# A written order for the first five convolution runs, and what VectorE makes in them

## The chip, the cores and the metric

The kernel runs on the 8 cores of one Trainium2 chip. Each core has a matrix engine (TensorE, PE in the profile), VectorE (DVE), ScalarE (ACT), GpSimd (POOL) and SyncE (SP), which issues the transfers. Two cores share one image, each making half of the output channels. The metric is the device time of the slowest core, in microseconds.

## What is computed

The input is 4 images of 64 x 64 pixels with 128 channels. Layer 0 is a gated residual block: two 3 x 3 convolutions, a gate, a causal attention over the 4096 pixels, a projection. Layer 1 is a linear attention and a mixture of experts over normalised tokens. Cut to what matters:

```python
c1 = conv_same(elu(x), W1, b1)              # 128 -> 128 channels
c2 = conv_same(c1, W2, b2)                  # 128 -> 256
a, b = split(c2, 2)
c3 = a * sigmoid(b)
q, k, v = c3 @ Wq + bq, c3 @ Wk + bk, c3 @ Wv + bv
probs = masked_softmax(q @ k.T / scale)     # strictly causal
x = x + c3 + tile(probs @ v, 8) @ W3 + b3
t = x.reshape(4, 4096, 128)
z = layernorm(t); t = t + (z @ z.T) @ z
t = t + expert_ffn(layernorm(t))
```

## The kernel before

Each core holds its image with channels on the partitions. The rows of the image are cut into 8 groups of 8 rows (512 pixels). A convolution of one group is a **run**: ("c1", g) for the first, ("c2b", g) and ("c2a", g) for the two halves of the second. A run is 12 chunks of 3 matmuls, 36 in all. The x direction is done with transformed inputs and weights ("forms"): four combinations of neighbouring columns, so that two output columns cost four products where six stood. Each number is split into a high and a low float32r part; a chunk multiplies high by high, high by low and low by high.

For group g of x the steps are: `load` (SP), `exp_x` (ACT), `elu` (DVE), `forms_x` (DVE for the first four groups, POOL after), `high_x` (ACT, rounds into `xp` or, for group 1, `cp`), `low_x` (DVE, subtracts). A run's first six chunks (the "sum" forms) fill one bank, the last six (the "own" forms) the other. `copy_m` (ACT) copies the sum bank to `mc`, `add_m` (POOL) makes sum and difference of its halves in `ms`, `pixels` (DVE) adds the own bank, `ms` and the bias. For c1 the result `crow` gets `forms_c` (POOL, only group 2 on DVE), `high_c` (ACT) and `low_c` (DVE) into `cp`, the input of the second convolution. For c2b and c2a follow `tanh` (ACT and DVE) and `gate` (POOL), which writes `c3`. There are two banks for all runs, `cbank`, taken in turn: the sum chunks of a run wait for `copy_m` of the run before, its own chunks for the `pixels` of the run before.

The weights have the same steps: W1 and W2 are loaded raw, `make_weights` forms two combinations (three operations; W1's on DVE, W2's on POOL), ACT makes the high parts `w1s[:, 0]` and `w2s[:, 0]`, DVE the low ones.

The order is one list, `plan()`. `attention_steps` orders the attention; `conv_steps` puts the steps of the convolution behind chunks by fixed distances (`COPY_LATER`, `FC_LATER` and others); the two are merged by due times (`SLACK`, `MARGIN`). Every engine walks this list and issues only its own steps, in the list's order, each behind semaphores. So where a step stands in the list sets its place in the queue of its engine, and nothing else. The runs come as c1 0, c1 1, c1 2, c2b 0, c2a 0, c1 3, c2b 1, c2a 1, c1 4 and so on: c2b g needs the first convolution of group g + 1. Behind nine chunks of c1 3 stands `qkv` 0, the first q and k product, which waits for gate 0 and for `ready`, the last of the setup (on DVE: W3 summed over the heads, two scales and biases `hb`).

Of the kernel before, what the change touches and what calls it, by code (L numbers as in the profile page):

```python
# [192 lines left out]

def conv_steps():
# [8 lines left out]
    out = [[("load", 0), ("load", 1), ("small_in",), ("exp_x", 0), ("exp_x", 1), ("w1_sums",), ("elu", 0),  # L203
            ("forms_x", 0), ("w1_own",), ("w1_low",), ("high_x", 0), ("low_x", 0), ("load", 2), ("exp_x", 2),
            ("w2",), ("elu", 1), ("forms_x", 1)]]
# [1668 lines left out]
```

## Time and profile before

| | us |
|---|---|
| median of 3 runs (399.23 to 400.96) | 400.93 |
| the profiled execution | 400.35 |
| its span, core 7 | 398.4 |
| spans of the other cores | 393.0 to 397.2 |
| PE busy (share of the span) | 344.1 (86%) |
| DVE | 270.5 (68%) |
| ACT | 161.2 (40%) |
| POOL | 131.1 (33%) |

A span runs from the first to the last instruction of a core. The rows further down are of core 7, whose span is the longest. A number in a timeline is the recorded start and length of an instruction, or of several alike in a row.

### The profile page before, as it was taken

What the parts mean: (1) busy time and instruction counts of PE and PEld (TensorE: products, weight loads), DVE (VectorE), ACT (ScalarE), POOL (GpSimd) and SP (SyncE); (2) the same over time, 40 slices, a digit from 0 to 9 for tenths busy, and PEclk for the clock granted to TensorE, in tenths of its full rate; (3) what the DMA queues carried; (4) which work ended last, traced back from release to release, by engine and by line L of the source; (5) the groups of instructions that cost most, each with busy time, mean ns of one, the idle gap of its engine ahead of it and who ended that gap; (6) DMA issues with size and microseconds to landing.
All of it is one profiled execution on the core that took longest, in us unless ns stands there. A gap on an engine that the chain in (4) does not pass through costs nothing. (4 is left out here: it accounts for less than half of the span.)

```text
span 398.4 us, 6378 instructions; the slowest of 8 cores (393.0 to 398.4 us)
## 1 busy us (share of the span) xinstructions
PE 344.1 (86%) x2364; PEld 254.1 (64%) x2364; DVE 270.5 (68%) x624; ACT 161.2 (40%) x273; POOL 131.1 (33%) x149
## 2 busy tenths in 40 slices
PE   4656798797899999997998998999988886698995
PEld 1556798797797887785876664655533685376322
DVE  4999956694776977756867968989831348673023
ACT  2443424241414433433434544556577327722001
POOL 5464476876673353330230121110210027400000
PEclk9668699998989999998999999999999999889998
DMA  7610100300000000000000006917900079619902
GB/s 181 181 41 2 34 33 2 86 0 0 2 2 0 29 0 28 0 2 27 2 1 28 0 2 174 317 63 221 331 3 2 3 213 321 239 52 322 338 30 107
DMA packets 8031, 34.03 MB, mean 85 GB/s; under 512 B 1344, under 2 KB 1984, under 8 KB 4800
## 3 DMA queue, kind: packets, MB, share of 16 engines
q1 hardware_dynamic: 8000, 33.62, 26.6%
q8 instruction: 19, 0.31, 0.3%
q14 instruction: 12, 0.10, 0.1%
HBM read 32.57 MB, written 1.05 MB: 84 GB/s over the span
## 5 line engine op out<-in xcount | busy, mean ns | idle before, releaser
L1381 DVE TENSOR_REDUCE mpart<-ps 128x1 f32<-128x512 f32 (+2 forms) x144 | 86.2, 637 | 24.8 <-PE ps L791 23.8
L1148 ACT ACTIVATE ex<-ps 128x512 f32<-128x512 f32 (+1 forms) x136 | 75.0, 586 | 69.2 <-PE ps L813 52.3
L718 PE MATMUL ps<-cp,w2s 128*128 128x256 f32 (+1 forms) x576 | 93.7, 301 | 3.8 <-issue 2.5
L718 PEld LDWEIGHTS ps<-cp,w2s 128*128 128x128 f32 x576 | 83.9, 202 | 11.0 <-issue 6.3
L813 PE MATMUL ps<-qm,kst 128*128 128x512 f32 (+2 forms) x144 | 52.9, 400 | 4.8 <-DVE kst L1362 2.6
L791 PE MATMUL ps<-kst,qst 128*128 128x512 f32 (+2 forms) x144 | 56.0, 408 | 0.7 <-DVE kst L1362 0.6
L718 PE MATMUL ps<-xp,w1s 128*128 128x256 f32 (+1 forms) x252 | 40.9, 315 | 7.7 <-DVE xp L1314 7.0
L718 PEld LDWEIGHTS ps<-xp,w1s 128*128 128x128 f32 x252 | 37.0, 213 | 12.7 <-issue 7.6
L843 PE MATMUL ps<-ex,vs 128*17 128x512 f32 (+2 forms) x288 | 38.4, 562 | 2.9 <-ACT ex L1148 2.9
L813 PEld LDWEIGHTS ps<-qm,kst 128*128 128x128 f32 x144 | 26.2, 190 | 19.3 <-ACT ex L1148 8.5
L791 PEld LDWEIGHTS ps<-kst,qst 128*128 128x128 f32 x144 | 27.1, 193 | 15.1 <-ACT ex L1148 7.7
L1743 POOL TENSOR_SCALAR rs<-mv 128x4 f32<-128x4 f32 x8 | 1.8, 227 | 96.0 <-issue 83.0
L1718 POOL TENSOR_TENSOR p<-p 128x256 f32<-128x256 f32 x24 | 19.9, 827 | 37.2 <-ACT p L1116 37.2
L1116 ACT ACTIVATE p<-ps 128x512 f32<-128x512 f32 x24 | 14.3, 595 | 42.8 <-PE ps L718 42.8
L1719 POOL TENSOR_TENSOR p<-p 128x256 f32<-128x256 f32 x24 | 20.2, 844 | 0.0
L1336 DVE SCALAR_TENSOR_TENSOR p<-ps,cols,p 128x512 f32<-128x512 f32 x16 | 12.0, 748 | 11.5 <-PE ps L718 4.2
L1730 POOL TENSOR_TENSOR c<-p 128x512 f32<-128x512 f32 x8 | 10.5, 1307 | 26.2 <-DVE p L1336 26.2
L420 POOL TENSOR_TENSOR z2t<-T 128x512 f32<-128x512 f32 x7 | 8.1, 1158 | 24.6 <-DVE T L1331 16.7
L843 PEld LDWEIGHTS ps<-ex,vs 128*17 128x17 f32 x288 | 5.0, 95 | 12.8 <-ACT ex L1148 7.7
L1416 DVE TENSOR_TENSOR xn<-ps,xn 128x512 f32<-128x512 f32 x8 | 5.5, 685 | 11.2 <-PE ps L868 11.1
L1314 DVE TENSOR_TENSOR xp<-zt,xp 128x1280 fp32r<-128x1280 f32 (+1 forms) x7 | 11.7, 1675 | 1.9 <-ACT xp L1107 1.9
L1178 ACT ACTIVATE z<-T,rs 128x128 f32<-128x128 f32 x25 | 10.5, 483 | 6.1 <-DVE rs L1537 6.1
(203 smaller groups left out, 564.7 us busy)
## 6 DMA issues: line engine op xcount, KB each, us to landing
wa<-in_f SPq DMA_DIRECT2D x11, 1024.0 KB, 13.7
late<-in_f SPq DMA_DIRECT2D x6, 1024.0 KB, 15.1
xn<-in_x_nat SPq DMA_DIRECT2D x8, 256.0 KB, 3.9
zt<-in_f SPq DMA_DIRECT2D x2, 1024.0 KB, 8.1
T<-in_f SPq DMA_DIRECT2D x2, 1024.0 KB, 7.6
z<-in_f SPq DMA_DIRECT2D x2, 1024.0 KB, 10.8
xi<-in_x_cm SPq DMA_DIRECT2D x6, 320.0 KB, 3.0
T<-in_w SPq DMA_DIRECT2D x1, 1152.0 KB, 10.5
```

The costliest lines, as they stand in the source:

```text
L718: mm = pe.matmul(acc[:, a, dst, :], w[:, wi, dy, form, lo:lo + C], x[:, xi_, src, form, :], start=(m == wi == xi_ == 0), stop=(m >= HALF - ...
L791: mm = pe.matmul(bank[:, 0:w], qst[:, g % 2, 128 * r:128 * r + 128], kst[:, GT * c:GT * c + w], start=True, stop=(c < g))
L813: mm = pe.matmul(bank[:, at:at + w], kst[:, 128 * i:128 * i + 128], qm[:, g % 2, q0:GT], start=(at == 0), stop=not diag, skip_group_check= ...
L843: mm = pe.matmul(pvbank[QUAD * q:QUAD * q + VW, q0:GT], vs[:, i, :], e[:, at:at + w], start=(i < 4 and not (g == 0 and i > 0)), stop=(i >= ...
L1116: act.activation(mc, conv_bank((k, g, "sum")), ACT.Copy).then_inc(m_copied.sem, 1)
L1148: act.activation(ex[:, n % ESL, 0:w], ring(("exp", g, u))[:, 0:w], ACT.Exp).then_inc(e_out.sem, 1)
L1178: ins = act.activation(z2[:, 128 * tile:128 * tile + 128], T[:, tile, :], ACT.Identity, bias=rs[:, n % LS, 2, r:r + 1], scale=rs[:, n % LS ...
L1314: dve.tensor_tensor(x_forms(g)[:, 1, rows, :, :], vx[:, rows, :, :], x_forms(g)[:, 0, rows, :, :].bitcast(F32), ALU.subtract).then_inc(x_l ...
L1336: ins = dve.scalar_tensor_tensor(out=(sg if k == "c2b" else ya).rearrange("p (n a) -> p a n", a=2), in0=own, scalar=cols[:, col:col + 1], ...
L1381: dve.tensor_reduce(mpart[:, g % 2, r, c:c + 1], ring(st)[:, 0:w], AX.X, ALU.max).then_inc(smax.sem, 1)
L1718: pool_e.tensor_tensor(ms[:, 0:GT // 2], mc[:, 0:GT // 2], mc[:, GT // 2:], ALU.add)
L1719: pool_e.tensor_tensor(ms[:, GT // 2:], mc[:, 0:GT // 2], mc[:, GT // 2:], ALU.subtract).then_inc(m_added.sem, 1)
```

## The change

1. A table `HEAD` orders all steps up to the fifth run, c2a 0, by hand; `conv_steps` places only what comes later. The steps of x group 4 (exp, elu, forms) move behind the second chunk of c1 3. The x loads stand at the front of SP's list, the third ahead of the small weights.
2. In this stretch DVE makes all forms (`C_BY_DVE` now 0, 1, 2), the forms of W2, and the sums and differences of the first three runs (`SUMS_BY_DVE`). POOL is left with `add_m` from c2b 0 on, forms of x from group 4, forms of c from group 3, the gates.
3. W2 is prepared in two halves of output channels, first half 1, which c2b needs, then half 0, for c2a. c2a 0 waits for its half.
4. elu was exp (ACT), min(e, 1) - 1 and max(x, 0) + e (DVE). It is now r = relu(-x) and e = exp(-r) on ACT, and max(e - 1, x) on DVE, in all groups.
5. The setup is split: scales and biases (`scales`) and the conversions for the masks (`masks`) stand in the table, and the sum over W3 (`w3`) stands ahead of the first exponentials, with a semaphore of its own.

```diff
-C_BY_DVE = (2,)
+C_BY_DVE = (0, 1, 2)
+SUMS_BY_DVE = tuple(("c1", g) for g in range(3))
...
+HEAD_RUNS = 5
+HEAD = [
+    ("load", 0), ("load", 1), ("small_in",), ("load", 2), ("rest_in",), ("load", 3), ("load", 4),
...
+    ("low_x", 3), ("forms_c", 2), ("tanh", 0), ("high_c", 2), ("scales",), ("low_c", 2), ("masks",),
+    ("copy_m", "c2a", 0), ("add_m", "c2a", 0),
+]
...
+            if n + d >= HEAD_RUNS * CHUNKS:
+                out[min(n + 1 + d, len(runs))] += steps
...
+        if (k, g, part) == ("c1", 3, 1):
+            later(0, ("exp_x", 4), ("elu", 4), ("forms_x", 4))
...
+                if n == g == half == 0:
+                    pe.wait_ge(s_lo, 6)
...
-                act.activation(elu_rows(g)[:, rows, 1:1 + IW], xi[:, g % 2, rows, :], ACT.Exp).then_inc(elu_exp.sem, 1)
+                e = elu_rows(g)[:, rows, 1:1 + IW]
+                act.activation(e, xi[:, g % 2, rows, :], ACT.Relu, scale=-1.0).then_inc(elu_neg.sem, 1)
+                act.wait_ge(elu_neg.sem, elu_neg.at(g))
+                act.activation(e, e, ACT.Exp, scale=-1.0).then_inc(elu_exp.sem, 1)
...
-                dve.tensor_scalar(e, e, 1.0, -1.0, ALU.min, ALU.add).then_inc(elu_min.sem, 1)
-                dve.wait_ge(elu_min.sem, elu_min.at(g))
-                dve.scalar_tensor_tensor(out=e, in0=xi[:, g % 2, rows, :], scalar=0.0, in1=e, op0=ALU.max,
-                                         op1=ALU.add).then_inc(elu_out.sem, 1)
+                dve.scalar_tensor_tensor(out=e, in0=e, scalar=-1.0, in1=xi[:, g % 2, rows, :], op0=ALU.add,
+                                         op1=ALU.max).then_inc(elu_out.sem, 1)
```

VectorE before, from the low part of x 0 to the pixels of c1 0. `zt<-` are forms of x, `xp` and `cp<-zt` low parts of x, `T<-xi` and `p<-xi` the elu, `T<-ps` pixels:

```order
L1314 TENSOR_TENSOR xp<-zt,xp 128x1152
L1300 TENSOR_SCALAR p<-p 128x10x64
L1302 SCALAR_TENSOR_TENSOR p<-xi,p 128x10x64
L420 TENSOR_TENSOR zt<-p 128x10x2x32
L422 TENSOR_TENSOR zt<-p 128x10x32
L423 TENSOR_TENSOR zt<-p 128x10x32
L1300 TENSOR_SCALAR T<-T 128x10x64
L1302 SCALAR_TENSOR_TENSOR T<-xi,T 128x10x64
L1314 TENSOR_TENSOR cp<-zt,cp 128x1280
L1331 SCALAR_TENSOR_TENSOR T<-ps,cols,p 128x8x32 x2
```

And now the piece that ends at the same pixels, from behind the forms of x 1 (`w2s<-` is the low part of W2, `p<-p` the sums of c1 0):

```order
L1289 TENSOR_TENSOR w2s<-T,w2s 128x3x128
L1290 SCALAR_TENSOR_TENSOR w2s<-T,w2s 128x3x128
L1381 TENSOR_TENSOR cp<-zt,cp 128x1280
L1369 SCALAR_TENSOR_TENSOR T<-T,xi 128x10x64
L433 TENSOR_TENSOR zt<-T 128x10x2x32
L435 TENSOR_TENSOR zt<-T 128x10x32
L436 TENSOR_TENSOR zt<-T 128x10x32
L606 TENSOR_TENSOR p<-p 128x256
L607 TENSOR_TENSOR p<-p 128x256
L1398 SCALAR_TENSOR_TENSOR T<-ps,cols,p 128x8x32 x2
```

The low part of x 1 stands ahead of the elu of x 2 now, a half of W2 ahead of it, and the sums are VectorE's.

ScalarE before, up to the sum copy of c2a 0, the first of the two `p<-ps` at the end (`cp<-z2t` is the high part of c, `xp<-` of x, `T<-xi` the exp, `p<-p` the tanh; the single `p<-ps` is the copy of c2b 0):

```order
L1125 ACTIVATE cp<-z2t 128x1024
L1107 ACTIVATE xp<-zt 128x1280
L1097 ACTIVATE T<-xi 128x10x64
L1116 ACTIVATE p<-ps 128x512
L1125 ACTIVATE cp<-z2t 128x1024
L1130 ACTIVATE p<-p 128x512
L1116 ACTIVATE p<-ps 128x512 x2
```

And now; the first `p<-ps` is the copy of c2b 0, the last row that of c2a 0:

```order
L1111 ACTIVATE w2s<-ex 128x3x2x128
L1160 ACTIVATE p<-ps 128x512
L1151 ACTIVATE xp<-zt 128x1280
L1174 ACTIVATE p<-p 128x512
L1169 ACTIVATE cp<-z2t 128x1024
L1117 ACTIVATE identr<-con 128x128
L1118 ACTIVATE vsel<-con 128x16
L1119 ACTIVATE maskr<-zr 128x256
L1160 ACTIVATE p<-ps 128x512
```

Before, the high part of c 2 and the tanh stood between the two copies; now the high part of x 3, which stood ahead of the first, and the three conversions of the masks stand there too, and the high part of c 2 has gone behind the tanh.

GpSimd before, from the sums of c2b 0 to gate 0 (`p<-p` sums, `zt<-T` forms of x 4, `c<-p` the gate):

```order
L1718 TENSOR_TENSOR p<-p 128x256
L1719 TENSOR_TENSOR p<-p 128x256
L420 TENSOR_TENSOR zt<-T 128x10x2x32
L422 TENSOR_TENSOR zt<-T 128x10x32
L423 TENSOR_TENSOR zt<-T 128x10x32
L1718 TENSOR_TENSOR p<-p 128x256
L1719 TENSOR_TENSOR p<-p 128x256
L1730 TENSOR_TENSOR c<-p 128x512
```

And now:

```order
L606 TENSOR_TENSOR p<-p 128x256
L607 TENSOR_TENSOR p<-p 128x256
L606 TENSOR_TENSOR p<-p 128x256
L607 TENSOR_TENSOR p<-p 128x256
L433 TENSOR_TENSOR zt<-T 128x10x2x32
L435 TENSOR_TENSOR zt<-T 128x10x32
L436 TENSOR_TENSOR zt<-T 128x10x32
L1787 TENSOR_TENSOR c<-p 128x512
```

The forms of x 4 have moved behind the sums of c2a 0 and stand directly ahead of the gate.

## Rows read from the trace of the kernel before

**Rows 1.** Busy time by stretch: span, each engine's us (x instructions), granted clock, DMA.

```profile
30.00:40.00 10.00, 6.53 (x42) 6.32 (x42) 9.96 (x11) 3.51 (x5) 4.28 (x5) 0.84 0.01 2
```

**Rows 2.** Timeline of TensorE: start, length, line, operands, [idle before <-releaser].

```profile
15.33 6.88 PE L718 MATMUL ps<-xp,w1s 128*128 128x256 f32 x36 [3.54 <-DVE xp L1314]
26.56 6.52 PE L718 MATMUL ps<-cp,w1s 128*128 128x256 f32 x36 [4.36 <-DVE cp L1314]
...
45.11 11.57 PE L718 MATMUL ps<-cp,w2s 128*128 128x256 f32 x72 [2.48 <-issue]
56.51 3.41 PE L718 MATMUL ps<-xp,w1s 128*128 128x256 f32 x27
61.03 1.12 PE L773 MATMUL ps<-c,wqs 128*128 128x512 f32 x2 [1.11 <-DVE hb L1289]
...
71.11 2.46 PE L718 MATMUL ps<-cp,w2s 128*128 128x256 f32 x18 [1.34 <-DVE p L1336]
```

**Rows 3.** Timeline of VectorE, instructions with GpSimd idle.

```profile
5.75 0.56 DVE L427 TENSOR_TENSOR ex<-c 128x384 f32<-128x384 f32 x1 [2.56 <-DMA c<-in_w]
...
10.52 0.76 DVE L420 TENSOR_TENSOR zt<-T 128x576 f32<-128x576 f32 x1
11.20 0.47 DVE L422 TENSOR_TENSOR zt<-T 128x288 f32<-128x288 f32 x1
...
24.27 0.83 DVE L1302 SCALAR_TENSOR_TENSOR T<-xi,T 128x640 f32<-128x640 f32 x1
25.02 1.49 DVE L1314 TENSOR_TENSOR cp<-zt,cp 128x1280 fp32r<-128x1280 f32 x1
26.42 0.87 DVE L1331 SCALAR_TENSOR_TENSOR T<-ps,cols,p 128x256 f32<-128x256 f32 x2
...
37.20 1.21 DVE L1349 TENSOR_TENSOR cp<-z2t,cp 128x1024 fp32r<-128x1024 f32 x1
...
48.51 0.48 DVE L1300 TENSOR_SCALAR T<-T 128x640 f32<-128x640 f32 x1
```

**Rows 4.** The same timeline, the elu of group 1, with GpSimd at work.

```profile
15.62 2.32 DVE L1302 SCALAR_TENSOR_TENSOR p<-xi,p 128x640 f32<-128x640 f32 x1
```

**Rows 5.** Timeline of GpSimd: a form of W2, a form of x, the gate.

```profile
15.41 1.86 POOL L427 TENSOR_TENSOR ex<-T 128x768 f32<-128x768 f32 x1 [9.16 <-DMA zr<-in_masks]
...
53.30 1.71 POOL L423 TENSOR_TENSOR zt<-T 128x320 f32<-128x320 f32 x1
...
57.67 1.31 POOL L1730 TENSOR_TENSOR c<-p 128x512 f32<-128x512 f32 x1 [1.00 <-DVE p L1336]
...
70.23 1.28 POOL L420 TENSOR_TENSOR zt<-T 128x640 f32<-128x640 f32 x1
71.47 0.74 POOL L422 TENSOR_TENSOR zt<-T 128x320 f32<-128x320 f32 x1
```

**Rows 6.** Timeline of ScalarE: exp of x 2, a conversion, a sum copy, a high part.

```profile
18.48 0.76 ACT L1097 ACTIVATE T<-xi 128x640 f32<-128x640 f32 x1 [5.25 <-DMA xi<-in_x_cm]
...
20.60 0.30 ACT L1071 ACTIVATE identr<-con 128x128 fp32r<-128x128 f32 x1
...
39.82 0.60 ACT L1116 ACTIVATE p<-ps 128x512 f32<-128x512 f32 x1 [6.29 <-PE ps L718]
42.08 1.06 ACT L1125 ACTIVATE cp<-z2t 128x1024 fp32r<-128x1024 f32 x1 [1.66 <-POOL z2t L423]
```

**Rows 7.** TensorE by stretch of 1 us: busy, granted clock, DMA share, GB/s.

```profile
25.00:26.00 1.00, 0.00 (x0) 0.50 0.00 0
...
30.00:31.00 1.00, 1.00 (x7) 0.53 0.00 0
```

**Rows 8.** Timeline of VectorE around the first fold.

```profile
85.62 0.65 DVE L1300 TENSOR_SCALAR T<-T 128x640 f32<-128x640 f32 x1
...
100.96 0.69 DVE L1381 TENSOR_REDUCE mpart<-ps 128x1 f32<-128x512 f32 x1 [3.70 <-PE ps L791]
```

**Rows 9.** Timeline of TensorE at the first fold.

```profile
92.79 1.12 PE L868 MATMUL ps<-con,dg 128*128 128x128 f32 x4 [2.46 <-DVE dg L1401]
```

More of the change, by code:

```diff
@@ L191 @@
 FORMS_OF = {"own": (0, 3), "sum": (1, 2)}
+HEAD_RUNS = 5
+HEAD = [
+    ("load", 0), ("load", 1), ("small_in",), ("load", 2), ("rest_in",), ("load", 3), ("load", 4),
+    ("exp_x", 0), ("w1_own",), ("elu", 0), ("w1_sums",), ("forms_x", 0), ("exp_x", 1), ("w1_low",),
+    ("high_x", 0), ("low_x", 0), ("elu", 1), ("w2_own", 1), ("forms_x", 1),
+    ("high_x", 1), ("w2_own_low", 1), ("low_x", 1), ("small",),
+    ("copy_m", "c1", 0), ("exp_x", 2), ("elu", 2), ("forms_x", 2), ("high_x", 2), ("add_m", "c1", 0), ("pixels", "c1", 0),
+    ("low_x", 2), ("copy_m", "c1", 1), ("forms_c", 0), ("high_c", 0), ("w2_forms", 1), ("low_c", 0),
+    ("w2_sums", 1), ("add_m", "c1", 1), ("pixels", "c1", 1), ("forms_c", 1), ("copy_m", "c1", 2), ("w2_own", 0),
+    ("w2_sum_low", 1), ("high_c", 1), ("low_c", 1),
+    ("w2_forms", 0), ("exp_x", 3), ("w2_sums", 0), ("add_m", "c1", 2), ("pixels", "c1", 2), ("w2_own_low", 0), ("w2_sum_low", 0),
+    ("elu", 3), ("forms_x", 3), ("copy_m", "c2b", 0), ("add_m", "c2b", 0), ("high_x", 3), ("pixels", "c2b", 0),
+    ("low_x", 3), ("forms_c", 2), ("tanh", 0), ("high_c", 2), ("scales",), ("low_c", 2), ("masks",),
+    ("copy_m", "c2a", 0), ("add_m", "c2a", 0),
+]
 def conv_steps():
@@ L202, in conv_steps @@
             runs += [("c2b", g, n) for n in range(CHUNKS)] + [("c2a", g, n) for n in range(CHUNKS)]
[L203 to L205 removed]
+    out = [HEAD]
     out += [[r] for r in runs]
@@ L212, in conv_steps @@
         if part == CHUNKS - 1:
-            later(PIX_LATER, *([("small",)] if (k, g) == ("c1", 0) else []), ("pixels", k, g))
+            later(PIX_LATER, ("pixels", k, g))
             if k == "c1":
@@ L1063, in w1_sums, with w2_own, w2_sums, masks_high @@
                 act.activation(w1s[:, 0, :, 1:3, :], w1f, ACT.Copy, scale=0.5).then_inc(s_w1h, 1)
-            def w2_own():
-                act.wait_ge(s_w2, 32)
+            def w2_own(half):
+                cut = slice(C * half, C * half + C)
+                act.wait_ge(s_w2, 16)
+                act.activation(w2s[:, 0, :, 0, cut], w2r[:, :, 0, cut], ACT.Copy)
+                act.activation(w2s[:, 0, :, 3, cut], w2r[:, :, 2, cut], ACT.Copy, scale=-1.0).then_inc(s_w2h, 1)
+            def w2_sums(half):
+                cut = slice(C * half, C * half + C)
+                act.wait_ge(s_w2f, 3 * W2_ORDER[half] + 3)
+                act.activation(w2s[:, 0, :, 1:3, cut], w2f[:, :, :, cut], ACT.Copy, scale=0.5).then_inc(s_w2h, 1)
+            def masks_high():
                 act.wait_ge(s_con, 16)
-                act.activation(w2s[:, 0, :, 0, :], w2r[:, :, 0, :], ACT.Copy)
-                act.activation(w2s[:, 0, :, 3, :], w2r[:, :, 2, :], ACT.Copy, scale=-1.0).then_inc(s_w2h, 1)
+                act.wait_ge(s_masks, 16)
                 act.activation(identr[:, :], ident, ACT.Copy)
@@ L1074, in w2_own @@
                                ACT.Copy).then_inc(s_seta, 1)
-            def w2_sums():
-                act.wait_ge(s_w2f, 3)
-                act.activation(w2s[:, 0, :, 1:3, :], w2f, ACT.Copy, scale=0.5).then_inc(s_w2h, 1)
             def small():
```

87 lines of the change are left out of this document (51 added, 36 removed).

## The prediction, made before the changed kernel ran

> **What bounds the kernel now.** The page comes first: TensorE is the busiest engine over the whole span, so an average would say that work on VectorE (DVE) costs nothing. The stretches of ten microseconds say otherwise for the first 50 us: there VectorE is busy 9.96 of 10 us and TensorE (PE) 6.5, at a mean clock of 0.84 [rows 1]. The change lies there, so the next view is TensorE's timeline with its releasers [rows 2]. TensorE's runs start at 15.33, at 26.56, a third some ten us later, and at 45.11 us, and each time it has waited for a low part made by VectorE ("DVE xp", "DVE cp"; the last is put down to "issue", but it needs VectorE's low part of c 1, which in its list is the instruction ahead of the pixels at 44.9). From 45.11 it runs on; its next waits are 1.11 us at 61.03 (the first q/k product, for the bias "hb", the last of the setup) and 1.34 us at 71.11. So the head is VectorE's list of instructions, in order, up to 45 us.
>
> The same operations have two prices on VectorE. With GpSimd idle [rows 3] they are short; with GpSimd at work on SBUF they stretch: the elu step of 640 elements takes 2.32 us at 15.62 while GpSimd's weight form runs from 15.41 [rows 4, 5], and 0.83 at 24.27 [rows 3]. An instruction that waits for nothing starts some 0.08 us before the recorded end of the one ahead (10.52 + 0.76 against 11.20), so I take each price less 0.08. With the prices of [rows 3] the list from the elu of group 1 (15.1) to the low part of c 1 (45.0) is three elu steps in two operations (0.5 + 0.85), three x forms (0.8 + 2 x 0.42 = 1.6), two x low parts (1.4), two c low parts (1.15), two pixels (0.8) and the four w2 low parts, at twice 384 elements each (0.9): 4.05 + 4.8 + 2.8 + 2.3 + 1.6 + 3.6 = 19.2 us. It took 29.9. Nearly 11 us of the head are stretch.
>
> **The change, part by part.**
> *GpSimd leaves the head.* The forms of w2, of c 0 and c 1, and three pairs of sums go to VectorE. Added there: w2 forms, six of 384 elements at 0.56 + 0.03 [rows 3] = 3.5; three pairs of 256 elements, each operation no dearer than the 0.47 of a 288 one, 0.8 a pair = 2.4; two forms of c at 1.35 (512, 256 and 256 elements; those of x with 576 and twice 288 take 0.76 and 0.47 each, less overlap), together 2.7. Sum 8.6 us. Removed: one TENSOR_SCALAR of 0.49 per group, four in the head = 2.0, and the stretch, since GpSimd has nothing to do from 6.3 us until the sums of c2b 0.
>
> *Walk to the first second-convolution run.* ScalarE (ACT) takes two operations for its part of elu 0, 8.4 to 9.8, and VectorE one, so this one starts at 9.85 (9.65 before); VectorE fills the wait with the first low parts of w1, which stood behind it. x low 0 ends at 14.7 and TensorE starts at 14.8. From there VectorE's row is: elu 0.8, forms 1.6, half of w2 low 0.95, wait 0.4 for ScalarE's high part (1.28), low 1.5: 20.0. Wait 0.5 for the two exp operations (0.76 each, after ScalarE's copy of 0.60 [rows 6]), elu 0.85, forms 1.65, sums 0.8, pixels 0.9, low 1.4: 26.1. c forms 1.3, w2 forms 1.7, c low 1.15, sums 0.8, pixels 0.9: 31.9. c forms 1.35, w2 low 0.95, wait 0.15, c low 1.25: **35.6 us**, against 45.1. TensorE's work until then is no bound: three runs of 36 matmuls at the 6.88 and 6.52 us of before [rows 2] fit into the 20.8 us.
>
> *The next two runs.* After 35.6: w2 forms 1.7, sums 0.8, pixels 0.9, w2 low 1.9, elu 0.85, x forms 1.6, pixels 0.75, wait 0.55, x low 1.45, c forms 1.35: 47.4. Here the new order bites. On ScalarE the copy of c2a 0's sums stands behind the high part of c 2 and the three conversions for the masks, and both of TensorE's banks hang on that copy. TensorE has ended c2a 0 near 46.3 (18 matmuls of c2b 0 at 6.88 / 36 = 0.19, its second half at 39.0 behind the pixels of c1 2, 36 more at 3.41 / 27 = 0.127, and 0.4 for the pixels of c2b 0). The copy is done at 47.4 + 1.06 + 0.8 + 0.6, less overlap, = **49.7** (1.06 and 0.60 [rows 6]; 0.8 is an estimate for three conversions, of which the first takes 0.30), and c1 3 starts there, 6.8 us earlier than 56.51 (27 matmuls in 3.41 behind c2a 0, [rows 2]). A wait of 3.4 us replaces a run without gap.
>
> *The forms of x 4.* They now stand on GpSimd behind the sums of c2a 0 and ahead of gate 0, where before they stood ahead of those sums. From 49.7: sums 1.45 (two of 256 elements, under the 0.74 of one of 320), pixels 0.7, elu 0.85, forms 1.28 + 0.74 + 0.72 less overlap = 2.65, gate 1.31 [rows 5]: **56.7**. The q/k product waits for gate 0. The scales that it waited for in the old order (61.03) are made in the head, and the sum over w3 moves far behind. So the gain at this product is 61.03 - 56.7 = **4.3 us**. If the x 4 forms meet two-input work of VectorE, their last piece costs 1.7 rather than 0.72 (1.71 is its length at 53.30 [rows 5]): 57.7, gain 3.3.
>
> *Clock.* TensorE stood from 22.2 and its granted clock was down to 0.50 at 25; it restarted at 26.56 and was still at 0.53 from 30 to 31 [rows 7]. So both waits (3.4 us before c1 3; 27 matmuls at 0.19 end at 54.8, and 1.9 us are left to the q/k product) leave c1 3 and the start of c2b 1 at the lower level, 1.2 GHz. Before the product this is hidden by gate 0; after it the slow matmuls cost about 1.0 us, which eats most of the 1.34 us that TensorE waited at 71.11 for the pixels of c2b 1. That chain (pixels c1 3, c forms 3, sums, pixels) starts 4 us earlier and carries the gain.
>
> *Behind it.* Groups 5 to 7 gain 0.5 to 0.65 us of VectorE each and cost ScalarE one more 0.76 us. ScalarE's next copy waits for TensorE in each of these places, so that is nothing. If that cover were gone it would be 0.76 each. Where VectorE works without a gap ahead of the first fold, at 85.62 it has a TENSOR_SCALAR of 0.65 [rows 8], and TensorE waits 2.46 us for the end of that stretch at 92.79 [rows 9]: **0.65 us** more. The sum over w3 (1024 elements, 2 us by the 1.49 of 1280 and more) lands in front of the second group's maxima, where VectorE stood 3.70 us [rows 8]; nothing. On SP the third x load goes ahead of the small weights; before it had landed for 18.48 [rows 6], and it is needed at 19, so it costs nothing; x 3 and x 4 are asked for ahead of need.
>
> Sum: 4.3 + 0.65 = 5.0 us. The profiled execution took 400.35 us (span 398.4); the same off the median 400.93 is 395.9. What follows 100 us is TensorE-bound or moves as one, loads of the last stage included, since they wait for semaphores of that work.
>
> **A rule against the rows.** The price that decides is VectorE's with GpSimd idle. The stretched elu step ended 0.7 us behind GpSimd's operation: 15.41 + 1.86 = 17.27, and 15.62 + 2.32 = 17.94 [rows 4, 5], as if the one had stood until the other was done. The Trainium skill, page "SBUF — State Buffer", section "SBUF: two separate sides", says that VectorE with two SBUF inputs (or in a two-port mode) and GpSimd take a port pair as an exclusive lock, the later one blocking for the whole instruction. By it all stretch goes with GpSimd and the first second-convolution run starts at 35.6; with the average stretch of before (29.9 / 19.2) on the 20 us of work from 14.7 it would start at about 46.
>
> **Rivals.**
> *A, the forecast* (chance 0.55): 394.5 to 397.3.
> *B, the second wait is shorter* (0.18): c1 3 starts 6.8 us earlier, and VectorE, which has little to do from 53 to 57 us, lets GpSimd run clean; with the fold's wait shorter, half clock behind it may go too (25 matmuls at 0.19 rather than 0.127: 1.6), and the gain nears 7 us: 393.5. Against it: gate 0 stands behind x 4's forms.
> *C, most is given back* (0.19): slow forms (1.0), the slow clock not hidden (1.0) and pixels of c2b 1 again late leave 2 to 3 us: 398.4. It decides if c1 3 starts after 51.
> *D, slower* (0.08): the stretch is VectorE's own (or comes of DMA) and not GpSimd's. The list from 14.7 to 47.4 holds 31 us of work; 14% more eats the 4.3 us, and half of before's stretch (28%) is 8.7 us: 4.4 us slower, with 1 us of half clock in longer waits and the 0.65 of the fold 4.7: 405.6. The 0.83, 1.49 and 1.21 us rows [rows 3], all in the same head with GpSimd idle, speak against it.
> That the change does nothing would need both effects to cancel; that case is the middle of C and D.
>
> **Numbers.** Predicted 395.9. Range: down to the middle of B, 392.8, up to the end of C, 399.6; outside lie half of B and D. What a measurement tells from no change is 0.5%, 2.0 us: faster below 398.9 holds A, B and 0.07 of C = 0.80; same 0.12; slower 0.08.
>
> **What would show it.** VectorE busy to 10 of 10 between 20 and 45 with no operation stretched and GpSimd idle; first matmul of w2s at 35.6 (33 to 38); a wait of TensorE of 3 to 4 us ended by ScalarE's copy, near 50; a second, ended by GpSimd's gate, near 57; granted clock of 0.5 behind both; the fold's wait near 1.8 us. A stretched row with GpSimd idle, or a run start after 39, would make the forecast wrong; so would a q/k product held by anything but gate 0.

## The result, and the profile after

The changed kernel takes **395.44 us** (median of five executions, four of them from 394.53 to 397.17) against 400.15 of the kernel before, run beside it (399.23 to 400.96). The ratio is **0.988, 95% interval 0.985 to 0.991**. In some executions of every kernel the cores of one die have a lower granted clock and the time is longer (403.12 us here); these are left out of all ranges and ratios, which leaves `copy_first` and `elu_only` below without a ratio, and of the trace of `pool_noise` only the head is used. The forecast was 395.9. The total is right, but the larger of the two terms that it is summed from is not: 2.2 us came of 4.3, and 2.3 us that the sum did not have made up for it.

| us | before | after |
|---|---|---|
| profiled execution | 400.35 | 395.44 |
| its span | 398.4 (core 7) | 393.4 (core 3) |
| PE busy | 344.1 | 338.5 |
| DVE | 270.5 | 262.7 |
| ACT | 161.2 | 167.6 |
| POOL | 131.1 | 111.0 |

The stretches of ten us of the kernel after, on its slowest core (columns as in [rows 1]):

```profile
20.00:30.00 10.00, 8.21 (x57) 8.00 (x56) 9.17 (x16) 4.49 (x6) 0.00 (x0) 0.84 0.13 34
30.00:40.00 10.00, 6.86 (x52) 6.27 (x50) 9.64 (x20) 6.09 (x9) 0.00 (x0) 0.98 0.00 1
...
50.00:60.00 10.00, 7.23 (x31) 6.53 (x32) 2.81 (x4) 3.63 (x8) 6.61 (x8) 0.66 0.14 33
```

VectorE is as full as before, but makes 20 instructions from 30 to 40 us where it made 11, and GpSimd does nothing there. The new loss stands in the last line: from 50 to 60 us VectorE is busy for 2.81 us and TensorE's mean clock is 0.66.

TensorE's timeline after, the places of [rows 2] and [rows 9]:

```profile
16.03 6.01 PE L750 MATMUL ps<-xp,w1s 128*128 128x256 f32 x36 [4.02 <-DVE xp L1381]
...
36.83 2.34 PE L750 MATMUL ps<-cp,w2s 128*128 128x256 f32 x18 [1.36 <-issue]
...
51.81 6.09 PE L750 MATMUL ps<-xp,w1s 128*128 128x256 f32 x27 [3.32 <-ACT p L1160]
58.86 1.10 PE L807 MATMUL ps<-c,wqs 128*128 128x512 f32 x2 [0.96 <-POOL c L1787]
...
90.08 0.66 PE L903 MATMUL ps<-con,dg 128*128 128x128 f32 x4 [2.37 <-DVE dg L1468]
```

The first run of the second convolution starts at 36.83 where it started at 45.11. Both forecast waits are there: 3.32 us for ScalarE's copy, 0.96 for gate 0. On this core the first run starts at 16.03, not 15.33, so what follows counts from that first matmul: c2b 0 starts 20.8 us behind it (forecast 20.8, before 29.8), c1 3 35.8 (34.9 forecast), the q/k product 42.8 (41.9 forecast, 45.7 before).

VectorE after, with GpSimd idle up to 40.11 and then at work (`p<-p` are the sums of c1 2, `w2s<-` the low parts of W2, the last row the low part of x 3):

```profile
38.64 0.42 DVE L607 TENSOR_TENSOR p<-p 128x256 f32<-128x256 f32 x1
...
39.88 0.55 DVE L1289 TENSOR_TENSOR w2s<-T,w2s 128x384 fp32r<-128x384 f32 x1
40.35 1.10 DVE L1290 SCALAR_TENSOR_TENSOR w2s<-T,w2s 128x384 fp32r<-128x384 f32 x1
41.36 1.55 DVE L1297 SCALAR_TENSOR_TENSOR w2s<-ex,w2s 128x384 fp32r<-128x384 f32 x2
...
46.71 1.49 DVE L1381 TENSOR_TENSOR xp<-zt,xp 128x1280 fp32r<-128x1280 f32 x1 [0.68 <-ACT xp L1151]
```

And GpSimd in the same kernel, from its first work on the sums of c2b 0 to gate 0:

```profile
40.11 0.91 POOL L606 TENSOR_TENSOR p<-p 128x256 f32<-128x256 f32 x1 [33.87 <-DVE T L1398]
40.99 1.05 POOL L607 TENSOR_TENSOR p<-p 128x256 f32<-128x256 f32 x1
...
54.81 1.28 POOL L433 TENSOR_TENSOR zt<-T 128x640 f32<-128x640 f32 x1 [1.65 <-issue]
56.05 0.73 POOL L435 TENSOR_TENSOR zt<-T 128x320 f32<-128x320 f32 x1
56.74 0.72 POOL L436 TENSOR_TENSOR zt<-T 128x320 f32<-128x320 f32 x1
57.42 1.29 POOL L1787 TENSOR_TENSOR c<-p 128x512 f32<-128x512 f32 x1
```

As long as GpSimd stands, from the first matmul to 40.11, every VectorE operation has its short price [rows 3]. Beside the two sums of GpSimd at 40.11 and 40.99 three low parts of W2 stretch: 0.55 becomes 1.10, and two that take 1.02 with GpSimd idle take 1.55, 1.1 us in all. The prediction's list priced them unstretched, though it left these very sums on GpSimd. ScalarE at the copy of c2a 0:

```profile
50.48 0.29 ACT L1117 ACTIVATE identr<-con 128x128 fp32r<-128x128 f32 x1
50.68 0.20 ACT L1118 ACTIVATE vsel<-con 128x16 fp32r<-128x16 f32 x1
50.78 0.40 ACT L1119 ACTIVATE maskr<-zr 128x256 fp32r<-128x256 f32 x1
51.09 0.57 ACT L1160 ACTIVATE p<-ps 128x512 f32<-128x512 f32 x1
```

And TensorE's granted clock (third figure from the end) at the second wait and behind the first fold:

```profile
51.00:52.00 1.00, 0.19 (x1) 0.22 (x2) 0.83 (x1) 1.00 (x3) 0.26 (x1) 0.50 0.00 0
...
57.00:58.00 1.00, 0.90 (x5) 0.62 (x3) 0.00 (x0) 0.00 (x0) 1.00 (x2) 0.62 0.19 74
...
91.00:92.00 1.00, 1.00 (x10) 1.00 (x10) 0.07 (x1) 0.00 (x0) 0.00 (x0) 1.00 0.00 0
```

After the copy wait TensorE is granted 1.2 GHz until past 57 on this core. Behind the fold's wait of 2.37 us it is granted 2.4 GHz here, where the slowest core before had 1.2 GHz behind a wait of 2.46 us:

```profile
93.00:94.00 1.00, 1.00 (x6) 1.00 (x6) 0.00 (x0) 0.00 (x0) 0.33 (x1) 0.50 0.00 0
```

### The profile page after: what moved, and what is told of

Same layout as the page of the kernel before. It is cut to its first block and busy times, and to the rows that moved or that the text cites. A ratio compares the mean times of both kernels' runs of the same rounds, so it can differ in the third digit from the quotient of the medians.

```text
span 393.4 us, 6399 instructions; the slowest of 8 cores (389.4 to 393.4 us)
## 1 busy us (share of the span) xinstructions
PE 338.5 (86%) x2364; PEld 248.4 (63%) x2364; DVE 262.7 (67%) x638; ACT 167.6 (43%) x284; POOL 111.0 (28%) x134
## 5 line engine op out<-in xcount | busy, mean ns | idle before, releaser
L750 PE MATMUL ps<-cp,w2s 128*128 128x256 f32 (+1 forms) x576 | 90.7, 293 | 4.7 <-DVE p L1403 1.9
L750 PEld LDWEIGHTS ps<-cp,w2s 128*128 128x128 f32 x576 | 80.2, 193 | 12.4 <-issue 5.2
L750 PE MATMUL ps<-xp,w1s 128*128 128x256 f32 (+1 forms) x252 | 41.8, 319 | 9.0 <-DVE xp L1381 4.0
L750 PEld LDWEIGHTS ps<-xp,w1s 128*128 128x128 f32 x252 | 37.6, 217 | 14.1 <-issue 11.6
L877 PE MATMUL ps<-ex,vs 128*17 128x512 f32 (+2 forms) x288 | 39.2, 575 | 2.9 <-ACT ex L1192 2.9
L606 POOL TENSOR_TENSOR p<-p 128x256 f32<-128x256 f32 x21 | 17.0, 811 | 74.6 <-ACT p L1160 40.7
L607 POOL TENSOR_TENSOR p<-p 128x256 f32<-128x256 f32 x21 | 16.7, 793 | 0.0
L1151 ACT ACTIVATE xp<-zt 128x1280 fp32r<-128x1280 f32 (+1 forms) x7 | 8.7, 1242 | 9.8 <-DVE zt L436 8.6
```

The costliest lines, as they stand in the source:

```text
L606: eng.tensor_tensor(ms[:, 0:GT // 2], mc[:, 0:GT // 2], mc[:, GT // 2:], ALU.add)
L607: eng.tensor_tensor(ms[:, GT // 2:], mc[:, 0:GT // 2], mc[:, GT // 2:], ALU.subtract).then_inc(m_added.sem, 1)
L750: mm = pe.matmul(acc[:, a, dst, :], w[:, wi, dy, form, lo:lo + C], x[:, xi_, src, form, :], start=(m == wi == xi_ == 0), stop=(m >= HALF - ...
L877: mm = pe.matmul(pvbank[QUAD * q:QUAD * q + VW, q0:GT], vs[:, i, :], e[:, at:at + w], start=(i < 4 and not (g == 0 and i > 0)), stop=(i >= ...
```

## The experiments

The theory: the stretch is GpSimd's, the written order and the new elu gain it back, and the copy of c2a 0 and the forms of x 4 give part of it away again. The rivals: the stretch is VectorE's own; the gain is elu's alone; the two late places cost nothing.

Single executions of one kernel lie up to 4.5 us apart, so each kernel is also read by its milestones: the start of certain matmuls in its trace, in us behind the first matmul of c1 0, each the median over the 8 cores. "Fold" is the first `dg` product, "exp" the first one of the exponentials behind it, and the last column says on how many cores the way from fold to exp took about 5.7 us or more (half clock, 1.2 GHz) rather than 4.4 to 4.5. Each row is one execution.

| kernel | ratio [95%] | c2b 0 | q/k 0 | q/k 1 | fold | exp | end | half clock |
|---|---|---|---|---|---|---|---|---|
| before | 1 | 29.8 | 44.8 | 62.2 | 77.1 | 82.9 | 380.5 | 8 |
| after | 0.988 [0.985, 0.991] | 21.0 | 43.0 | 60.0 | 74.6 | 79.8 | 377.1 | 3 |
| pool_back | 0.999 [0.995, 1.003] | 25.5 | 47.2 | 64.2 | 78.8 | 83.6 | 381.7 | 3 |
| pool_noise | 1.007 [1.004, 1.010] | 29.3 | 51.3 | 68.0 | | | | |
| old_elu | 1.001 [0.998, 1.004] | 21.2 | 44.2 | 61.5 | 76.3 | 81.9 | 380.1 | 7 |
| elu_only | none | 28.6 | 43.1 | 60.1 | 74.7 | 80.2 | 378.0 | 6 |
| elu_again | 0.992 [0.989, 0.995] | 28.6 | 43.0 | 59.8 | 74.4 | 80.3 | 377.5 | 6 |
| gate_first | 0.982 [0.976, 0.987] | 20.6 | 40.4 | 58.2 | 72.8 | 78.4 | 376.1 | 5 |
| copy_first | none | 21.0 | 42.9 | 61.3 | 75.9 | 80.6 | 377.7 | 3 |
| both_first | 0.982 [0.975, 0.989] | 20.6 | 39.3 | 57.1 | 71.6 | 77.6 | 374.8 | 8 |
| both_warm | 0.979 [0.974, 0.985] | 20.6 | 39.4 | 56.9 | 72.5 | 77.0 | 374.3 | 0 |
| sums_four | 0.993 [0.988, 0.998] | 20.7 | 41.7 | 59.7 | 74.2 | 79.9 | 378.1 | 5 |
| gate_warm | 0.983 [0.978, 0.987] | 20.8 | 40.4 | 58.2 | 72.8 | 77.2 | 374.5 | 0 |
| all_warm8 | 0.977 [0.971, 0.982] | 20.6 | 38.0 | 55.6 | 70.2 | 74.7 | 371.4 | 0 |

### GpSimd's part

The changed kernel with the forms of W2, of c 0 and c 1, and the sums of the first three runs on GpSimd again, in the same order:

```diff
-C_BY_DVE = (0, 1, 2)
-SUMS_BY_DVE = tuple(("c1", g) for g in range(3))
+C_BY_DVE = (2,)
+SUMS_BY_DVE = ()
...
-            make_weights(dve, raw, w2f[:, :, :, cut], s_w2f, 3 * W2_ORDER[half])
+            make_weights(pool_e, raw, w2f[:, :, :, cut], s_w2f, 3 * W2_ORDER[half])
```

> The changed kernel with its table, but the forms of W2, the forms of c 0 and 1 and the sums of the first three runs made by GpSimd again. Theory (VectorE's head is stretched by GpSimd's two-input work): VectorE has 8.6 us less to do, yet the first run of the second convolution starts 26 to 31 us behind the first matmul of c1 0 rather than 20.8, VectorE shows elu steps of over 1 us again, and the whole is 3 to 6 us slower than the changed kernel, near the kernel before. Rival (VectorE's own work sets the head, whoever else works): the start comes earlier than 20.8, and the whole is no slower than the changed kernel.

The whole gain is gone (0.999). c2b 0 starts 4.5 us later than in the changed kernel, 25.5 us behind the first matmul, a little under the 26 to 31 expected, and the elu steps of the head do not stretch (0.82 and 0.83 us), since GpSimd does nothing beside them. VectorE's timeline of this kernel shows two other reasons: other operations stretch (the low part of x 2 from 1.49 to 1.94 us, that of c 0 from 1.22 to 2.00), and VectorE waits for work of GpSimd, for the sums directly and for the forms of c through ScalarE's high part:

```profile
25.04 1.94 DVE L1374 TENSOR_TENSOR xp<-zt,xp 128x1280 fp32r<-128x1280 f32 x1 [0.56 <-ACT xp L1151]
29.15 2.00 DVE L1409 TENSOR_TENSOR cp<-z2t,cp 128x1024 fp32r<-128x1024 f32 x1 [2.18 <-ACT cp L1169]
33.41 0.88 DVE L1391 SCALAR_TENSOR_TENSOR T<-ps,cols,p 128x256 f32<-128x256 f32 x2 [2.25 <-POOL p L607]
```

That mixes two causes, so the next run adds one alone: 20 additions on GpSimd whose results nobody reads, behind the low part of x 0, and nothing else changed.

```diff
+            for n in range(20):
+                pool_e.tensor_tensor(zr[:, 2:4, :].rearrange("p a n -> p (a n)"), asb[:, 0:256], asb[:, 256:512],
+                                     ALU.add).then_inc(s_noise, 1)
+                pool_e.wait_ge(s_noise, n + 2)
```

> The changed kernel, with 20 additions of 256 elements on GpSimd behind the low part of x 0, whose result nobody reads; VectorE's and ScalarE's lists are untouched. Theory (port shared with GpSimd): VectorE's instructions of 0.5 to 0.8 us grow to over 1 us for as long as these 15 to 25 us of additions run, and the second convolution starts 4 to 10 us later than in the changed kernel; the whole is 3 to 8 us slower than the changed kernel. Rival (stretch is VectorE's own or comes of transfers): VectorE's prices and the start stay as they are, and so does the whole.

GpSimd's additions, and VectorE beside them (the first operation starts ahead of them and keeps its 0.82 us):

```profile
15.07 22.32 POOL L1770 TENSOR_TENSOR zr<-asb 128x256 f32<-128x256 f32 x20 [8.36 <-DVE xp L1383]
```

```profile
14.84 0.82 DVE L1371 SCALAR_TENSOR_TENSOR p<-p,xi 128x640 f32<-128x640 f32 x1
...
16.86 1.03 DVE L436 TENSOR_TENSOR zt<-p 128x320 f32<-128x320 f32 x1
...
20.81 2.03 DVE L1383 TENSOR_TENSOR cp<-zt,cp 128x1280 fp32r<-128x1280 f32 x1
22.76 1.36 DVE L1371 SCALAR_TENSOR_TENSOR T<-T,xi 128x640 f32<-128x640 f32 x1
...
29.11 0.88 DVE L1400 SCALAR_TENSOR_TENSOR T<-ps,cols,p 128x256 f32<-128x256 f32 x2
```

Most operations with two inputs in SBUF take about 0.54 us more, short or long: 0.48 to 1.03, 0.82 to 1.36, 1.49 to 2.03 (the forms of 640 elements 0.37 more, 0.83 to 1.20). Pixels, which read PSUM, stay at 0.88. c2b 0 starts 8.3 us later, and the kernel is 0.7% slower than before. The rival that the stretch is VectorE's own (D) is out. The growth is a piece that does not depend on the length of VectorE's operation, as if VectorE waited for one GpSimd instruction each time. GpSimd is held up as well: 22.32 / 20 = 1.12 us from one addition to the next, of which 0.08 are the gap between two, while the one beside the pixels takes 0.74.

### The table and the elu apart

`old_elu` is the changed kernel, its table and all else, with the old elu (exp; min and add; max and add). `elu_only` and its repetition `elu_again` are the kernel before with the new one. ScalarE's half of the edit of `old_elu`, VectorE's half left out:

```diff
-                act.activation(e, xi[:, g % 2, rows, :], ACT.Relu, scale=-1.0).then_inc(elu_neg.sem, 1)
-                act.wait_ge(elu_neg.sem, elu_neg.at(g))
-                act.activation(e, e, ACT.Exp, scale=-1.0).then_inc(elu_exp.sem, 1)
+                act.activation(elu_rows(g)[:, rows, 1:1 + IW], xi[:, g % 2, rows, :], ACT.Exp).then_inc(elu_exp.sem, 1)
...
```

> The changed kernel with the old elu (one operation on ScalarE, two on VectorE). Theory: VectorE's list up to the second convolution gets three TENSOR_SCALARs of 0.5 less the half us of wait for ScalarE, 1.0 us later; one more up to c1 3, 1.5 later there; at the fold 0.5 again: the whole is 1.5 to 2.5 us slower than the changed kernel. Rival (table and engines bring all of it): within 0.7 us of the changed kernel.

> The kernel before with only elu changed to two operations on ScalarE and one on VectorE. Theory (VectorE's list is the head): four TENSOR_SCALARs of 0.5 to 1.0 us leave it, so the second convolution starts 1.5 to 2.5 us earlier, and with 0.65 at the fold the whole gains 1.5 to 3 us. Rival (ScalarE's added 0.76 per group or GpSimd's list bounds the head): the start moves by under 0.5 us and the whole by under 1.

> The kernel before with the new elu and nothing else, once more, for an interval that the first run of it did not give. The theory that the list and the elu each pay only half alone: by core medians of that first trace the first exponentials' product comes 2.7 us earlier behind the first run than before, so the time is 397.0 to 398.5 (ratio 0.991 to 0.995), while the table with the old elu gave 1.001. The rival, that elu's gain in the first trace was that of a disturbed run, expects 399.5 to 400.5 (ratio 0.998 to 1.001), and the changed kernel's gain would then come only from both together.

The milestones of elu_only and of its repetition agree within 0.5 us. **All of the change but the elu is worth nothing that can be measured (1.001), the elu alone 0.8% (0.992), both 1.2% (0.988).** To take the new elu out of the changed kernel was expected to cost 1.5 to 2.5 us. It costs 1.3%, some 5 us by the ratios and 3.0 by the milestone of the end; at c2b 0 it costs 0.2 us and not 1.0. The rival that the gain is the elu's alone is not out: the intervals of elu_again and of the changed kernel overlap, and at the q/k product the two kernels stand at the same 43.0.

The table with the old elu starts c2b 0 8.6 us earlier than before and the q/k product 0.6 earlier. So a head that is 8.6 us shorter gave back 8.0 us up to that product. TensorE in that kernel:

```profile
36.28 2.35 PE L750 MATMUL ps<-cp,w2s 128*128 128x256 f32 x18 [1.34 <-issue]
...
51.80 4.97 PE L750 MATMUL ps<-xp,w1s 128*128 128x256 f32 x27 [3.33 <-ACT p L1157]
59.35 1.91 PE L807 MATMUL ps<-c,wqs 128*128 128x512 f32 x2 [2.58 <-POOL c L1786]
```

In the kernel before, the head was not what held this product. On all 8 cores it waits there for `hb`, the end of the setup on VectorE, for 1.5 to 1.6 us on seven cores and for the 1.11 us of [rows 2] on core 7; in elu_again it waits 1.4 to 1.6 us for the same. Gate 0 itself ends 43.2 us behind the first matmul before, 41.4 in elu_again, 42.8 in the changed kernel and 44.1 in old_elu (medians over the cores). So of the 1.8 us that the changed kernel gains at the product, 1.4 come of the setup that no longer stands there and 0.4 of an earlier gate. The new elu and the earlier setup in the old order of the rest would let the product start near 41.5, 1.5 us ahead of the changed kernel; that is an estimate from these figures (gate end 41.4, and the 27 matmuls of c1 3 end at 41.4 too), and it was not run.

The elu alone gains 1.2 us by c2b 0 (1.5 to 2.5 expected) and 1.8 by the q/k product, though nothing of GpSimd has moved: three of its removed operations stood in the head. From the q/k product to the fold, before and old_elu need 32.2 and 32.1 us, elu_again and the changed kernel 31.4 and 31.6. That is about the size of the prediction's 0.65 us for groups 5 to 7, but most of it lies ahead of the second product. From there to the fold, where the term stands, both kernels with the old elu need 14.8 us, and all with the new one but both_warm 14.6.

### The two places that give the gain back

The forms of x 4 (with their exp and elu) four chunks later in c1 3, so that gate 0 is ahead of them in GpSimd's queue; and the copy of c2a 0 directly behind the low part of x 3 in the table, so ahead of the high part of c 2 and the masks; and both:

```diff
-        if (k, g, part) == ("c1", 3, 1):
+        if (k, g, part) == ("c1", 3, 5):
```

```diff
-    ("low_x", 3), ("forms_c", 2), ("tanh", 0), ("high_c", 2), ("scales",), ("low_c", 2), ("masks",),
-    ("copy_m", "c2a", 0), ("add_m", "c2a", 0),
+    ("low_x", 3), ("copy_m", "c2a", 0), ("add_m", "c2a", 0), ("forms_c", 2), ("tanh", 0), ("high_c", 2), ("scales",),
+    ("low_c", 2), ("masks",),
```

> The changed kernel with the elu and the forms of x 4 moved behind the sums of c1 3, so that gate 0 stands ahead of them on GpSimd. Theory (forms of x 4 hold gate 0, one of two waits that give the head's gain back): gate 0 ends near 55.3 instead of 58.7 on the clock of the changed kernel's core 3; the q/k product then waits only for its matmuls, which run at half clock behind the wait for the copy, and starts about 1.0 us earlier (42.0 behind the first matmul of c1 0 instead of 43.0); the whole 0.5 to 1.5 us faster than the changed kernel. Rival (nothing of this is on the path behind 60 us): no change behind the q/k product.

> The changed kernel with the sum copy of c2a 0 and its sums moved ahead of the forms of c 2 and the masks. Theory: c1 3 starts without a gap, 3.3 us earlier, but its second half waits for the pixels of c2a 0, and gate 0 stays behind the forms of x 4: the q/k product starts only about 1.0 us earlier, the whole 0.5 to 1.5 us faster. Rival (the copy alone gives the gain back): the whole 3 us faster.

> Both moves together. Theory: neither wait is left but the pixels of c2a 0 (about 1.7 us); the q/k product starts about 5 us earlier than in the changed kernel (38 behind the first matmul of c1 0), and 4 to 5 us of it reach the end: near 391 us, a ratio of 0.977 to the kernel before. Rival (what lies behind 60 us is bound by GpSimd and VectorE, not by when TensorE is free): under 2 us of it reach the second q/k product.

gate_first brings the q/k product 2.6 us forward, not 1.0, and gains 0.6% on the changed kernel by the ratios, whose intervals just overlap. TensorE of its slowest core:

```profile
51.99 4.95 PE L750 MATMUL ps<-xp,w1s 128*128 128x256 f32 x27 [3.32 <-ACT p L1160]
56.77 1.02 PE L807 MATMUL ps<-c,wqs 128*128 128x512 f32 x2
```

The same 3.32 us of wait ahead of the 27 matmuls, and the product behind them waits for nothing: gate 0 ends at 55.6, 3.6 us behind the start of c1 3, where it was 6.9. The expectation of 1.0 was read from core 3 of the changed kernel, where these matmuls take 6.09 us, all at half clock. That is the long end of a scatter: in one execution of the changed kernel they take from 3.55 to 6.10 us on the 8 cores, 4.97 in the middle, and the product waits 0.95 to 3.47 us for the gate, 2.05 in the middle. In gate_first the middle is 4.96, so the gate's place has not changed the clock; it has taken the gate's wait away.

copy_first alone gains nothing at the product (0.1 us where 1.0 was expected); on its slowest core the second half of c1 3 and then the product wait for what stands behind the copy:

```profile
47.44 2.36 PE L750 MATMUL ps<-xp,w1s 128*128 128x256 f32 x18
52.74 2.06 PE L750 MATMUL ps<-xp,w1s 128*128 128x256 f32 x9 [2.94 <-DVE p L1403]
57.77 2.04 PE L807 MATMUL ps<-c,wqs 128*128 128x512 f32 x2 [2.97 <-POOL c L1787]
```

The 3.3 us wait ahead of c1 3 is gone; a wait of 2.9 us for the pixels has come, and that for the gate has grown from 2.05 to 2.8 us (medians). Together the edits bring 3.6 us (expected 5), and only 2.3 of it arrive at the end: 0.7 is lost by the second product, and 0.7 behind the fold, where all 8 cores fall to half clock.

### The clock at the fold

Unread 128-column products on TensorE ahead of the first fold's wait, in the form that the program already has for idle places: 16 on top of both_first, 8 on top of gate_first. A trace has two MATMUL records for each.

```diff
             def fold(g):
+                if g == 0:
+                    stay_warm(FOLD_WARM)
                 pe.wait_ge(dg_out.sem, dg_out.at(g))
```

> Both moves, and 16 products of 128 columns on TensorE ahead of its wait for the first fold, which add work and change no result. Theory: the half clock behind that wait (5.95 us from the fold to the first exponentials' product where it falls, 4.45 where it doesn't) is gone on every core, which takes 1.5 us from the cores that had it, and nothing from the others. Rival: the products themselves delay the fold, or the clock falls all the same.

> The forms of x 4 behind gate 0 and eight unread products of 128 columns ahead of the first fold's wait, the copy of c2a 0 where the changed kernel has it. If what the first fold costs behind its wait of 2.4 us is the half clock that four or five cores of eight see (5.9 us from the fold to the next product, 4.4 without), and eight products are enough to bridge the wait, all cores show 4.4 to 4.6, without the 0.9 us that sixteen cost: 392.0 to 393.0, against 393.4 without them. If eight are too few, cores stay mixed and the time is 393.4.

In both kernels no core shows the long way from fold to exp: 4.4 to 4.5 us on all 8, where their counterparts without the products had it on 8 and on 5. Sixteen products delay the fold itself by 0.9 us, eight by nothing (fold at 72.8 with and without). By milestones eight gain 1.1 us at exp and 1.6 at the end. The ratios (0.983 and 0.982, with intervals of about 0.005 to each side) don't resolve that.

### The sums of c2b 0, and all of it

```diff
-SUMS_BY_DVE = tuple(("c1", g) for g in range(3))
+SUMS_BY_DVE = tuple(("c1", g) for g in range(3)) + (("c2b", 0),)
```

> The changed kernel with the sums of c2b 0 on VectorE too, so that GpSimd does nothing ahead of the sums of c2a 0. If the us by which c1 3 came later than foreseen behind c2b 0 (15.0 us, not 14.1) is the stretch of three low parts of W2 (0.55 to 1.10 and two in 1.55) beside GpSimd's sums, these go back to 0.55 and 1.0 and VectorE pays 0.7 for the sums: c1 3 starts 14.6 to 14.8 behind c2b 0, and the first q/k product comes 0.3 earlier; time 395.0 to 395.5, ratio within 0.002 of the changed kernel's 0.988. If the stretch was VectorE's own (its output type or the wait for ScalarE's copy), those low parts stay at 1.1 and 1.5, and c1 3 comes 0.7 us later: 396.0.

VectorE of this kernel, core 3: the low parts of W2, a sum of c2b 0, and the low part of x 3.

```profile
39.96 0.55 DVE L1290 SCALAR_TENSOR_TENSOR w2s<-T,w2s 128x384 fp32r<-128x384 f32 x1
40.43 1.02 DVE L1297 SCALAR_TENSOR_TENSOR w2s<-ex,w2s 128x384 fp32r<-128x384 f32 x2
...
44.16 0.42 DVE L607 TENSOR_TENSOR p<-p 128x256 f32<-128x256 f32 x1
...
45.28 1.48 DVE L1381 TENSOR_TENSOR xp<-zt,xp 128x1280 fp32r<-128x1280 f32 x1
```

The 1.1 us of stretch go back as the theory says, so these low parts are not long of themselves. Of the 0.8 that the sums cost, 0.7 are hidden, since they fill VectorE's wait for the high part of x 3. So c1 3 starts 13.9 us behind c2b 0 and not the 14.6 to 14.8 expected, and the q/k product comes 1.3 us earlier, not 0.3. But 0.9 of it is lost by the second product, and at exp nothing is left: at the fold 5 cores fall to half clock, 3 in the changed kernel. Core 3 of this kernel, where the 9 and 54 matmuls behind the product take 2.25 and 7.60 us (1.64 and 6.64 on core 3 of the changed kernel):

```profile
57.38 1.10 PE L807 MATMUL ps<-c,wqs 128*128 128x512 f32 x2 [2.04 <-POOL c L1787]
57.92 2.25 PE L750 MATMUL ps<-xp,w1s 128*128 128x256 f32 x9
59.96 7.60 PE L750 MATMUL ps<-cp,w2s 128*128 128x256 f32 x54
67.78 2.44 PE L750 MATMUL ps<-cp,w2s 128*128 128x256 f32 x18 [0.22 <-DVE p L1403]
```

The ratio, 0.993, is no better than that of the changed kernel. Then all together, with eight products ahead of the fold:

> All of it: the forms of x 4 behind gate 0, the copy of c2a 0 directly behind the low part of x 3, the sums of c2b 0 on VectorE, and eight unread products ahead of the first fold. With sixteen and the sums on GpSimd it was 392.2; 0.3 from the sums and 0.5 from the shorter warm-up would give 391.2 to 391.8 (ratio 0.977 to 0.979). If the sums' gain is taken back by the pixels of c2b 0, which the half of c1 3 waits for here, and eight products leave some cores at half clock, it is 392.2 to 393.

**This is the best version: 0.977 (0.971 to 0.982), with times of 389.1 to 393.8 us beside 398.5 to 403.0, and its interval lies below that of the changed kernel.** The intervals of gate_first, both_first, both_warm and gate_warm overlap with it, so which of the last edits carries how much is read from the milestones. Of the 9.2 us that c2b 0 starts earlier than before, 6.9 are there at the q/k product, 8.2 at exp (with the clock at the fold, which the unread products set right) and 9.1 at the end; the changed kernel keeps 3.1 and 3.4 of its 8.8. Its slowest core (lines are one to three further down, for the added ones):

```profile
48.06 2.33 PE L751 MATMUL ps<-xp,w1s 128*128 128x256 f32 x18
52.59 1.35 PE L751 MATMUL ps<-xp,w1s 128*128 128x256 f32 x9 [2.20 <-DVE p L1406]
54.13 1.10 PE L808 MATMUL ps<-c,wqs 128*128 128x512 f32 x2 [0.19 <-POOL c L1790]
...
83.73 1.95 PE L736 MATMUL ps<-con 128*128 128x128 f32 x16
86.25 0.66 PE L906 MATMUL ps<-con,dg 128*128 128x128 f32 x4 [0.58 <-DVE dg L1471]
```

The pixels wait is 2.20 us, and the nine matmuls behind it take 1.35 us, at full clock; in copy_first nine took 2.06 behind 2.94. So the edits are worth more together than apart: copy_first and sums_four alone leave the product waiting for the gate (2.8 and 2.05 us), and gate_first alone leaves the 3.3 us ahead of c1 3.

## Why the prediction was right, and which steps missed

*VectorE's list is the head, and its stretch is GpSimd's.* Right, and shown by pool_noise. The sum of prices (20.8 us to c2b 0) was met: 20.80 on the profiled core, 21.0 in the median. The Trainium skill, page "SBUF — State Buffer", section "SBUF: two separate sides", describes this as an exclusive lock in which the later engine blocks for the whole instruction. The runs agree, since the piece added is about the same 0.54 us for most operations, short and long.

*The next two runs.* The step "w2 low 1.9" was mis-sized: 2.9 us were needed, because the sums of c2b 0, which the change leaves on GpSimd, run beside it. sums_four shows it. c1 3 starts 15.0 us behind c2b 0, not 14.1.

*The copy behind the high part and the masks; gate 0 behind the forms of x 4.* The copy's wait is as written (3.32 us, 3.4 forecast), and so are the 7.0 us from c1 3 to the product. The gate's wait is 0.96 us on this core where 1.9 was forecast, since the price of a matmul at half clock was too low: 0.19 is the mean of a run (6.88 / 36) that ended at full clock, and 27 matmuls in 6.09 us are 0.226 each. The gate's place costs 2.6 us, as gate_first shows, more than the 1.0 that core 3 suggested.

*The gain at the q/k product*: 4.3 us forecast, 61.03 - 58.86 = **2.2 measured**. This is the term that failed. 0.9 of the difference is the stretch above. The other 1.2 is the start: the sum took the first run 0.5 us earlier than before, but on the profiled core its first matmul came 0.7 us later. The median over the cores came 0.3 earlier, so that is one core's scatter (within one execution the first run starts anywhere between 12.7 and 16.0 us) and no effect of the change. The 61.03 that the term starts from is scatter too: counted from the first matmul it is 45.7 on core 7, but 44.6 to 44.9 on six of the 8 cores. By medians the product came 1.8 us earlier behind the first matmul, and elu_again, in the old order, has the same 1.8. So the shorter head itself brought nothing at this product, to which the term credits nearly the whole gain.

*The fold*: 0.65 us forecast. From the product to the fold it measured 0.5 on the slowest cores (31.76 to 31.22) and 0.6 by medians, of which 0.2 lie behind the second product, where the step had all of it. It did not come as a shorter wait, as the step had it (2.37, not 1.8): TensorE arrives earlier as well. What came on top was rival B's second effect: half clock behind the fold is gone on 5 of 8 cores of this execution, core 3 among them (fold to exp 5.8 us before, 4.5 after: 1.3). Between exp and the end another 1.0 came on the two profiled cores (0.3 by medians); where, these runs did not settle.

*The sum*: 2.2 + 0.5 + 1.3 + 1.0 = 5.0 us of span, against 4.3 + 0.65 = 5.0. The missing 2.1 us at the product and the unplanned 2.3 behind it cancel, so the time was met by luck. Rival B named the clock at the fold with 1.6 us, but its first effect, an earlier c1 3 and a gate that is not held, did not come.

*Half clock hidden behind gate 0*: right before the product. Behind it, a loss of 0.5 to 1.3 us in the next nine matmuls is seen on half of the cores only (on core 3 nine matmuls take 1.64 us, full clock). The wait for the pixels of c2b 1, which this loss was to eat on the way, is still 1.14 us on core 3 (1.34 before).

*Rival C* decides "if c1 3 starts after 51": it started at 51.8, 0.7 of it by the late first run. At the product C's 2 to 3 us are what was left (2.2), and the pixels of c2b 1 were late again, as C had it; the forms of x 4 were not slow (0.73 and 0.72 us). What lifted the whole above C came behind the fold.

What the prediction did not price apart is what each half of the change is worth. It gave the order and the engines nearly all of the gain, and without the elu they bring none.

## What to carry to other kernels

Price a list on VectorE with and without GpSimd beside it, and look for each GpSimd operation with two inputs that remains. When a head becomes shorter, order the steps right behind it anew: here, with the old elu, 8 of 8.6 us were gone by the first q/k product, and moving the copy, the gate and two sums, with eight unread products at the fold, was worth as much as the change itself (0.977 beside 0.988). Look also for what the next stage waits for before the head is touched: here it was the setup, on every core. Where rows show half clock behind a wait of TensorE, count it with the wait, and read it on all cores, since one core's matmuls misled an expectation here; a few unread products that end before the wait does took it away here at no cost.

## What the runs showed that was not expected

- Behind waits of one length the clock differs from core to core and from kernel to kernel. With the old elu the fold's wait is 2.46 us, and 15 of 16 cores (before, old_elu) were granted half clock for the next stretch. With the new one and no unread products it is 2.36, and in eight profiled executions 39 of 64 cores were: 3 of 8 in the changed kernel, all 8 in both_first. So the shorter wait does not settle it, and the 3 of 8 are those of one execution. It is worth about 1.4 us a core.
- Pixels (one input in PSUM) are not stretched by GpSimd (0.88 with and without), but a TENSOR_SCALAR with one input in SBUF is: 0.42 us at 49.40 with GpSimd idle, 0.94 at 88.42 beside it, both in the changed kernel:

```profile
49.40 0.42 DVE L1557 TENSOR_SCALAR p<-p 128x512 f32<-128x512 f32 x1
...
88.42 0.94 DVE L1557 TENSOR_SCALAR p<-p 128x512 f32<-128x512 f32 x1
```

- Two gains need not add, nor may they be judged one by one: copy_first alone 0.1 us at the product, sums_four 1.3, gate_first 2.6, all together 5.0.
